# Two-block vision tower on one core: four-bit rounding split between ScalarE and VectorE, the first normalisation on VectorE, a half tile side by side, embedding chunks from two queues

### Which function is being tuned?

```python
h = patches(x) @ W.T                                   # 576 x 768 times 768 x 256
h = h + mla(layernorm(h), W_DKV, W_UK, W_UV, W_UQ, W_O)   # 16 heads of 16, causal, per image
h = h + int8_linear(layernorm(h), rhs)                 # rows and columns scaled by absmax / 127
h = h + mqa(layernorm(h), Wq, Wkv, Wo)                 # 16 heads of 64, one k and v, rope, causal
h = h + ffn(layernorm(h))                              # 256 -> 1024 -> 256
...
def fake_quant_nvfp4(x, global_scale):                 # blocks of 16
    amax = max(abs(xb)); sc = clip(amax / 6 * global_scale, 0, 448)
    dq = float8_e4m3(sc) / global_scale
    return sign(xb) * nearest([0, .5, 1, 1.5, 2, 3, 4, 6], abs(xb) / dq) * dq
ffn(x):  hidden = silu(fq(x) @ fq(gate_w).T) * (fq(x) @ fq(up_w).T);  fq(hidden) @ fq(down_w).T
```

### What was edited?

Five things change.

- Rounding to four bits has three steps: add 0x20 to the upper half of the float32 word read as a 16-bit integer, mask it, clip it. For the halves of the weights and for the hidden values the first step goes from VectorE to ScalarE as an activation with bias 32 (`whalf`, `hhalf`); VectorE does the other two (`and_clip`). For the rounding of the normalised tokens (`ln3`) all three stay on VectorE, and its first two tiles are rounded one by one instead of together.
- The first normalisation (`nm0`) goes from ScalarE to VectorE, and VectorE adds the epsilon to its variance; GpSimd does one instruction for it instead of three.
- The output projections of the half tile write their two halves of 128 columns to partitions 0 to 63 and 64 to 127 of a bank (`tokens_out`); VectorE adds them in two instructions.
- Of the six chunks of the embedding's operands, those with odd numbers are issued from ScalarE's queue.
- The lists of all engines and the numbers of idle matmuls (474 before, 440 after) are new.

```diff
+def beside(t):
+
+    return P // rows(t)
...
-FP4_TILES = ((0, 1), (2,), (3, 4))
+FP4_TILES = ((0,), (1,), (2,), (3, 4))
...
-    ctx1.2 gate.0 pT1.3 wT4.4 out1.2 wT4.5 ctx1.3 xn3.1 out1.3 out1.4 xn3.2 gate.1 gate.2 xn3.3 xn3.4 hidT.0
-    gate.3 gate.4 hidT.1 hidT.2 down.0 down.1 down.2 hidT.3 hidT.4 down.3 down.4
...
+    xn3.0 out1.2 xn3.1 gate.0 wT4.4 pT1.3 v1.3 gate.1 ctx1.3 wT4.5 out1.3 out1.4 xn3.2 gate.2 hidT.0 down.0
+    xn3.3 xn3.4 gate.3 gate.4 hidT.1 down.1 hidT.2 down.2 hidT.3 hidT.4 down.3 down.4
...
 DVE_ORDER = steps("""
-    st0.0 st0.1 st0.2 wmax.0 st0.3 wmaxT.0 st0.4 wmaxB.0 rhsT.0 wscale.0 wmax.1 wround.0 shift0.0 wmaxT.1
-    prob0.0 wround.1 wmaxB.1 shift0.1 wscale.1 deq.0 shift0.2 prob0.1 prob0.2 st1.0 wmax.2 ln1.0 st1.1 st1.2
-    st2.0 ln1.1 ln1.2 shift0.3 st2.1 q1.0 prob0.3 wmaxT.2 k1.0 wround.2 st2.2 q1.1 k1.1 st1.3 st1.4 wmaxB.2
-    wround.3 ln1.3 q1.2 ln1.4 shift1.0 k1.2 st2.3 prob1.0 wscale.2 deq.1 shift1.1 wround.4 q1.3 prob1.1 k1.3
-    st3.0 st2.4 shift1.2 prob1.2 wround.5 st3.1 k1.4 q1.4 ln3.0 shift1.3 prob1.3 hidden.0 st3.2 fp4.0 ln3.1
-    st3.3 st3.4 hidden.1 hidden.2 ln3.2 fp4.1 fp4.2 hidden.3 hidden.4 fp4.3 fp4.4 down.0 down.1 down.2 down.3
-    down.4
+    st0.0 st0.1 st0.2 wmax.0 nm0.0 nm0.1 nm0.2 st0.3 st0.4 rhsT.0 wmaxT.0 nm0.3 nm0.4 wmaxB.0 wscale.0 wmax.1
+    shift0.0 wround.0 shift0.1 prob0.0 wround.1 wmaxT.1 prob0.1 wmaxB.1 wscale.1 deq.0 shift0.2 shift0.3 prob0.2
+    prob0.3 st1.0 st1.1 wmax.2 ln1.0 st1.2 ln1.1 st2.0 st1.3 st1.4 ln1.2 st2.1 q1.0 ln1.3 k1.0 st2.2 k1.1 st2.3
+    q1.1 ln1.4 k1.2 wround.2 wround.3 q1.2 wmaxT.2 shift1.0 st2.4 prob1.0 q1.3 wmaxB.2 wscale.2 deq.1 k1.3
+    shift1.1 st3.0 prob1.1 wround.4 q1.4 shift1.2 k1.4 wround.5 ln3.0 prob1.2 st3.1 shift1.3 ln3.1 prob1.3 st3.2
+    hidden.0 hidden.1 ln3.2 fp4.0 st3.3 st3.4 hidden.2 down.0 ln3.3 fp4.1 fp4.2 hidden.3 hidden.4 fp4.3 fp4.4
+    down.1 down.2 down.3 down.4
 """)
...
         @block.sync
         def _(sp):
-            for k in range(3):
+            for k in range(0, KC, 2):
                 sp.dma_start(emb_s[:, k, :], emb[k]).then_inc(d_emb[k], 16)
             sp.dma_start(cst[:, 0:C_COS], consts[:, 0:C_COS]).then_inc(d_cst, 16)
-            for k in range(3, KC):
-                sp.dma_start(emb_s[:, k, :], emb[k]).then_inc(d_emb[k], 16)
             sp.dma_start(w_a_s[:, :], w_a).then_inc(d_w0, 16)
             sp.dma_start(wraw[0][:, :], gate_w).then_inc(d_gate, 16)
             sp.dma_start(w_o0_rhs_s[:, :], w_o0_rhs).then_inc(d_o0, 16)
...
-            sp.wait_ge(wmagic, 2)
+            sp.wait_ge(whalf, 2)
             sp.dma_start(wraw[0][:, :], down_w).then_inc(d_down, 16)
...
             for step, i in POOL_ORDER:
-                if step in ("st0", "st1", "st2", "st3"):
+                if step == "st0":
+                    pool.wait_ge(var_ready[0], i + 1)
+                    pool.tensor_tensor(rstd[:, i:i + 1], ve[:, i:i + 1], mhalf[:, i:i + 1], ALU.pow).then_inc(norm_ready[0], 1)
+                elif step in ("st1", "st2", "st3"):
                     n = int(step[2])
...
+            for k in range(1, KC, 2):
+                act.dma_start(emb_s[:, k, :], emb[k]).then_inc(d_emb[k], 16)
...
-                elif step in ("nm0", "nm1", "nm2", "nm3"):
+                elif step in ("nm1", "nm2", "nm3"):
...
+                elif step == "hhalf":
+                    n = folds(i) * 512
+                    if i >= 2:
+                        wait_job(act, "hidT", i - 2)
+                    else:
+                        wait_job(act, "wT4", (5, 3)[i])
+                    act.wait_ge(hscaled, i + 1)
+                    act.activation(wq4[i % 2][:, 0:n].bitcast(U16), top_half(hid[:, i % 2, 0:n]).bitcast(U16), ACT.Copy,
+                                   bias=32.0).then_inc(hhalf, 1)
+                elif step == "whalf":
+                    w, u = i // 2, i % 2
+                    act.wait_ge(wmuled, i + 1)
+                    if i >= 2:
+                        act.wait_ge(wquant, i - 1)
+                    act.activation(w_magic[:, u, :].bitcast(U16), top_half(wraw[w % 2][:, u * 1024:(u + 1) * 1024]).bitcast(U16), ACT.Copy,
+                                   bias=32.0).then_inc(whalf, 1)
...
             def to_grid(z, src):
 
                 yield (dve.tensor_scalar(z.bitcast(U16), src.bitcast(U16), 0x20, None, ALU.add))
+                return (yield from and_clip(z))
+
+            def and_clip(z):
+
                 yield (dve.tensor_scalar(z.bitcast(U16), z.bitcast(U16), 0xFFC0, None, ALU.bitwise_and))
                 return dve.tensor_scalar(z, z, 6.0 * TINY, -6.0 * TINY, ALU.min, ALU.max)
...
                 yield (dve.bn_stats(st[:, t, :], h[:, t, :]))
-                dve.bn_aggr(mv[:, t, :], st[:, t, :]).then_inc(var_ready[n], 1)
+                if n == 0:
+                    yield (dve.bn_aggr(mv[:, t, :], st[:, t, :]))
+                    dve.tensor_scalar(ve[:, t:t + 1], mv[:, t, 1:2], 1e-5, None, ALU.add).then_inc(var_ready[n], 1)
+                else:
+                    dve.bn_aggr(mv[:, t, :], st[:, t, :]).then_inc(var_ready[n], 1)
 
             def add_to_h(name, t):
                 r = rows(t)
                 wait_job(dve, name, t)
-                dve.tensor_tensor(h[0:r, t, :], h[0:r, t, :], bank(name, t)[0:r, 0:DIM], ALU.add).then_inc(took[name], 1)
+                n = DIM // beside(t)
+                for k in range(beside(t)):
+                    last = dve.tensor_tensor(h[0:r, t, k * n:(k + 1) * n], h[0:r, t, k * n:(k + 1) * n], bank(name, t)[k * r:(k + 1) * r, 0:n], ALU.add)
+                last.then_inc(took[name], 1)
                 wait_taken(dve, name, t)
...
                 elif step == "wround":
                     w, u = i // 2, i % 2
-                    dve.wait_ge(wmuled, i + 1)
-                    if i >= 2:
-                        dve.wait_ge(wquant, i - 1)
-                    y, z = wraw[w % 2][:, u * 1024:(u + 1) * 1024], w_magic[:, i % 2, :]
-                    (yield from to_grid(z, top_half(y))).then_inc(wmagic, 1)
+                    dve.wait_ge(whalf, i + 1)
+                    (yield from and_clip(w_magic[:, u, :])).then_inc(wmagic, 1)
...
+                elif step == "nm0":
+                    dve.wait_ge(norm_ready[0], i + 1)
+                    dve.tensor_scalar(xn[:, i, :], h[:, i, :], mv[:, i, 0:1], rstd[:, i:i + 1], ALU.subtract, ALU.mult).then_inc(xn_ready[0], 1)
...
                 elif step == "fp4":
-                    if i >= 2:
-                        wait_job(dve, "hidT", i - 2)
-                    else:
-                        wait_job(dve, "wT4", (5, 3)[i])
-                    n = folds(i) * 512
-                    dve.wait_ge(hscaled, i + 1)
-                    (yield from to_grid(wq4[i % 2][:, 0:n], top_half(hid[:, i % 2, 0:n]))).then_inc(hround, 1)
+                    dve.wait_ge(hhalf, i + 1)
+                    (yield from and_clip(wq4[i % 2][:, 0:folds(i) * 512])).then_inc(hround, 1)
...
+            def tokens_out(name, t, lhs, w, chunks):
+
+                r, n = rows(t), DIM // beside(t)
+                b = begin(name, t)
+                for c in range(chunks):
+                    for k in range(beside(t)):
+                        last = pe.matmul(b[k * r:(k + 1) * r, 0:n], lhs(c), w[:, c, k * n:(k + 1) * n], start=(c == 0), stop=(c == chunks - 1))
                 end(last, name)
...
-                    product("out0", i, r, DIM, lambda c: ctx0[:, c, tok], lambda c: w_o0_s[:, c, :], DC)
+                    tokens_out("out0", i, lambda c: ctx0[:, c, tok], w_o0_s, DC)
...
-                    product("out1", i, r, DIM, lambda c: ctx1[:, c, tok], lambda c: w_o1_s[:, c, :], IC1)
+                    tokens_out("out1", i, lambda c: ctx1[:, c, tok], w_o1_s, IC1)
```

More of the change, by code:

```diff
@@ L131 @@
 PE_ORDER = steps("""
[L132 to L136, removed]
@@ L137 @@
-    qT1.3 kT1.3 ffn0.4 pT1.1 scores1.2 xn2.4 ctx1.1 k1.4 out1.1 q1.4 kT1.4 v1.2 v1.3 qT1.4 scores1.3 pT1.2 xn3.0
-    ctx1.2 gate.0 pT1.3 wT4.4 out1.2 wT4.5 ctx1.3 xn3.1 out1.3 out1.4 xn3.2 gate.1 gate.2 xn3.3 xn3.4 hidT.0
-    gate.3 gate.4 hidT.1 hidT.2 down.0 down.1 down.2 hidT.3 hidT.4 down.3 down.4
+    embed.0 embed.3 embed.4 xn0.0 xn0.1 xn0.2 wmaxT.0 q0.0 wmaxB.0 ckv.0 xn0.3 xn0.4 k0.0 q0.1 scores0.0
+    scores0.1 ckv.1 rhsQ.0 k0.1 wmaxT.1 v0.0 scores0.2 wmaxB.1 pT0.0 pT0.1 v0.1 v0.2 scores0.3 v0.3 ctx0.0
@@ new lines @@
+    ctx0.1 pT0.2 out0.0 out0.1 pT0.3 ctx0.2 ctx0.3 out0.2 wT4.0 wT4.1 xn1.0 ffn0.0 out0.3 out0.4 xn1.1 xn2.0
+    ffn0.1 q1.0 k1.0 xn2.1 xn1.2 ffn0.2 xn1.3 qT1.0 k1.1 ffn0.3 q1.1 kT1.0 xn2.2 v1.0 k1.2 kT1.1 qT1.1 q1.2
+    xn1.4 wmaxT.2 scores1.0 kT1.2 xn2.3 qT1.2 ffn0.4 q1.3 scores1.1 pT1.0 v1.1 wmaxB.2 ctx1.0 qT1.3 k1.3 out1.0
+    xn2.4 kT1.3 q1.4 scores1.2 pT1.1 v1.2 k1.4 ctx1.1 kT1.4 qT1.4 out1.1 scores1.3 pT1.2 ctx1.2 wT4.2 wT4.3
+    xn3.0 out1.2 xn3.1 gate.0 wT4.4 pT1.3 v1.3 gate.1 ctx1.3 wT4.5 out1.3 out1.4 xn3.2 gate.2 hidT.0 down.0
@@ L147 @@
```

(42 more changed lines are left out.)

### What did one profiled run look like?

One profiled execution on the slowest core, in us unless ns is written; L12 is line 12 of the kernel. 1 busy time (PEld: TensorE's weight loads), 2 busy tenths in 40 slices (PEclk: granted clock), 3 DMA queues, 4 the chain that ended last, 5 costly groups with the idle time before them and its releaser, 6 DMA issues.

```text
span 192.2 us, 5486 instructions
## 1 busy us (share of the span) xinstructions
PE 160.7 (84%) x2301; PEld 113.6 (59%) x2301; DVE 142.6 (74%) x323; ACT 89.0 (46%) x213; POOL 78.4 (41%) x103
## 2 busy tenths in 40 slices
PE   7979899897986979999999999797999950095943
PEld 7758556565764464758757776673767440043842
DVE  0007897999988589788988639695858599999991
ACT  2114767788656163269760560349550440065021
POOL 2005546430394244993345094600160824044660
PEclk9999999999999799999999999999999997579999
DMA  3899920050000000000000000000000000000003
GB/s 109 312 427 418 416 91 3 15 210 3 0 3 5 0 3 0 0 3 3 3 2 0 3 3 0 3 5 0 0 3 0 0 3 2 0 0 0 3 18 105
DMA packets 3128, 10.47 MB, mean 54 GB/s; under 512 B 608, under 2 KB 1312, under 8 KB 2464
## 3 DMA queue, kind: packets, MB, share of 16 engines
q1 hardware_dynamic: 2816, 10.13, 13.6%
q10 hardware_dynamic: 288, 0.00, 0.1%
HBM read 9.54 MB, written 0.59 MB: 53 GB/s over the span
## 4 chain that ended last, share of the span: by engine, by line
PE 43%; DVE 27%; POOL 9%; DMA 6%; ACT 5%; issue 4%; SPq 3%; DVEq 0%
PE ring L910 13%; PE ring L930 9%; DMA wraw<-in_gate_w 6%; POOL wraw L441 3%; PE ring L1166 3%; PE S L1136 3%; DVE area_b L857 3%; DVE blk_h L676 2%; PE ring L1120 2%; POOL wq L451 2%; PE ring L903 2%; DVE wq L685 2%; PE ring L1171 2%; DVE wq L684 2%; ACT area_c L490 2%
## 5 line engine op out<-in xcount | busy, mean ns | idle before, releaser
L418 POOL TENSOR_SCALAR ve<-mv 128x1 f32<-128x1 f32 x20 | 4.9, 245 | 48.8 <-DVE mv L705 47.8
L919 PE MATMUL ring<-warm_b 128*128 128x72 bf16 x474 | 19.8, 203 | 3.0 <-DVE area_b L857 1.7
L919 PEld LDWEIGHTS ring<-warm_b 128*128 128x128 bf16 x474 | 18.1, 103 | 5.1 <-DVE area_b L857 1.9
L523 ACT ACTIVATE xn<-h,neg_mr,rstd 128x256 f32<-128x256 f32 x20 | 11.9, 601 | 17.3 <-POOL neg_mr L423 17.2
L462 POOL TENSOR_TENSOR area_b<-area_b,blk_h 128x1024 f32<-128x1024 f32 (+1 forms) x5 | 9.1, 1820 | 25.7 <-DVE blk_h L673 25.7
L930 PE MATMUL ring<-w_b_s,xnT 128*128 128x512 f32 (+1 forms) x40 | 18.2, 644 | 0.3 <-issue 0.3
L910 PE MATMUL ring<-w_o_s,area_c 128*128 128x256 f32 (+1 forms) x80 | 18.3, 383 | 0.0
L910 PEld LDWEIGHTS ring<-w_o_s,area_c 128*128 128x128 f32 (+1 forms) x80 | 14.0, 179 | 3.0 <-issue 0.3
L490 ACT ACTIVATE area_d<-ring 100x288 f32<-100x288 f32 (+2 forms) x32 | 11.8, 408 | 7.6 <-PE ring L1171 5.1
L704 DVE BATCH_NORM_STATS2 st<-h 128x6 f32<-128x256 f32 x20 | 8.5, 423 | 8.0 <-ACT h L508 7.2
L451 POOL TENSOR_TENSOR wq<-w_magic,blk_w 128x1024 bf16<-128x1024 bf16 x6 | 11.6, 1929 | 6.8 <-DVE w_magic L686 6.8
(11 more groups left out here) (177 smaller groups left out, 383.9 us busy)
## 6 DMA issues: line engine op xcount, KB each, us to landing
area_a<-in_emb SPq DMA_DIRECT2D x6, 416.0 KB, 7.9
w_b_s<-in_w_b SPq DMA_DIRECT2D x1, 1152.0 KB, 16.2
wraw<-in_gate_w SPq DMA_DIRECT2D x1, 1024.0 KB, 11.4
wraw<-in_up_w SPq DMA_DIRECT2D x1, 1024.0 KB, 13.9
w_o_s<-in_w_o SPq DMA_DIRECT2D x1, 1024.0 KB, 18.5
wraw<-in_down_w SPq DMA_DIRECT2D x1, 1024.0 KB, 5.0
w_a_s<-in_w_a SPq DMA_DIRECT2D x1, 576.0 KB, 9.6
w_o_rhs_s<-in_w_o_rhs SPq DMA_DIRECT2D x1, 512.0 KB, 12.0
```

The lines of the kernel that those rows point to most:

```text
L523: act.activation(xn[:, i, :], h[:, i, :], ACT.Identity, bias=neg_mr[:, i:i + 1], scale=rstd[:, i:i + 1]).then_inc(xn_ready[n], 1)
L919: pe.matmul(ring[begun[0] % RING][:, 0:72], warm_b[:, :], warm_b[:, 0:72], start=True, stop=True)
```

### How fast was the old version?

| | us |
|---|---|
| median of 3 runs (range) | 193.96 (192.11 to 194.06) |
| the profiled execution, its own time | 194.01 |
| its span in the profile | 192.2 |
| busy: PE | 160.7 (84%) |
| busy: VectorE (DVE) | 142.6 (74%) |
| busy: ScalarE (ACT) | 89.0 (46%) |
| busy: GpSimd (POOL) | 78.4 (41%) |
| bytes moved by DMA | 10.47 MB |

### Did it help?

Change in run time: -3.9%.

The kernel after takes 185.91 us (median of 4 runs, 185.55 to 186.2) against 193.74 us before; the ratio is 0.961, 95% interval 0.955 to 0.967. It is 7.8 us faster; forecast were 6.4 us.

What follows compares the result with a forecast made beforehand. Bound by transfers and PE until the first projections, mostly PE in the middle, VectorE from about 150 to 187 us. Sum: 193.96 - 1.5 - 1.9 - 3 = 187.6 us, 8 times in 10 between 181.5 and 194.

Steps and rivals of the forecast that it cites:

- Half steps: First rounding step moved from VectorE to ScalarE, a hop later in the chain: 3 us less, from 4.4 us on VectorE.
- Half tile: Its output projections run side by side on PE: 1.5 us less in the second block, about 0.4 us in the first.
- Head: Embedding load at the start: two issuing queues fill it sooner, ending waits of PE and VectorE; 1.5 us less.
- The order of the middle: New order of work in the middle of the kernel, taken as neutral, with no gain or loss counted.
- The rival: Strongest way to slower: late first normalisation, ScalarE's 11 us more delaying evictions, PE waits up 8 us; 196 us; slower: 0.12.
- the normalisation behind the maximum: At the start, VectorE's list puts the first normalisation behind the 2.29 us maximum that waits for the gate weights.

### Why was the prediction right in sum, and what made the gain?

Forecast were 187.6 us, from 181.5 to 194, and measured 185.91 us.

**The main cause** of the gain of 7.8 us is the pair of new lists and half steps (the first rounding step of weights and hidden values) moved to ScalarE, together about 5 us of it. The new lists without any other part took 191.84 us, 2.0 to 2.3 us less than the kernel before beside them. With only the half steps put back on VectorE the new kernel took 188.57 us, so they are worth 2.7 us, the largest single part measured. The half steps need lists that let them run ahead: all other parts with the old lists took 202.91 us, where VectorE waited 17.0 us in all for half steps that stood late in ScalarE's list, against 0.5 us in the kernel after. That holds for the one placement tried.

**Half steps: 3 us were forecast, and 2.7 us measured.** The size held, but one number under it did not. The forecast started from 4.4 us that the step takes for four large tiles of hidden values; that held a stretch of 1.7 us in one of them, and the stretch stayed, in other instructions. With the steps back on VectorE in the new lists the four take 2.7 us. Also not all of the gain lies at the end: 1.7 us come behind the last output projection, the rest ahead of it.

**Half tile: 1.9 us were forecast, and about 0.4 us is shown.** The forecast took 1.5 us for the second block and 0.4 us for the first. PE's time did fall as forecast, by 1.7 us for the last two projections, from 7.29 to 5.59 us: a row of the same form elsewhere in the kernel was a good price for PE. The step that failed was to count PE's time there as the kernel's. Before, VectorE waited 1.65 us for PE ahead of the last addition; in the new lists it works there on the second tile's hidden values and waits for nothing, so the second block gains nothing. The kernel with the half tile put back took 187.3 us, 1.4 us more, but in its profile 1.5 of the 1.9 us of delay are there before the first instruction that differs, and 0.4 us come with the first block's half tile.

**Head: 1.5 us were forecast, and none can be measured.** The head is the two issuing queues and the first normalisation on VectorE. The step that failed was to take PE's wait of 1.24 us for a chunk and VectorE's wait for the gate weights as the price of the load. The gate weights landed 1.0 us earlier, but VectorE first needs two small loads that the change had put behind three chunks in ScalarE's queue. It had them at 14.15 us instead of 7.48, and its maximum of the gate weights started only 0.6 us earlier. By the first scores the head's parts do gain 1.8 us (30.54 us, against 32.31 us with them put back), but by the first output projection that is gone: PE then ran at a granted clock of 0.66 for some 5 us, which costs it 1.7 us, and with the head put back at 1.00. Both profiles of the kernel after show that lower clock; whether the earlier start causes it stays open. With the head put back the kernel took 183.63 to 186.64 us, beside a median of 185.42 us; runs at equal clocks leave room for 1 us at most.

**The order of the middle as neutral: wrong.** The new lists, put at nothing, bring 2.0 to 2.3 us by themselves. All of it lies behind the last projection, where 38.1 us follow instead of 40.9. The likely reason: VectorE spends about 4.8 us on one tile's hidden values; in the kernel before all of the second tile's lay behind the last projections, in the new lists they lie beside PE's projections. This is not shown by itself: with that one move undone the kernel took 185.38 to 192.01 us, too wide to settle it, and three of the four runs cost less than this reason asked for.

**Luck in the sum.** The half tile and the head were put too high, the lists too low by about 2 us. These errors partly cancel, so the forecast gain of 6.4 us comes nearer to 7.8 us than its terms deserve.

**The rival** was that ScalarE, with some 11 us more work, holds up evictions until PE's waits grow by 8 us, to give 196 us. It was not the outcome: ScalarE's busy time grew by 7.9 us, and PE's idle time fell from 31.5 to 24.8 us of the span. Something near it is what the old lists with the new parts show, at 202.91 us, though there it is VectorE that waits for ScalarE. The part of it that blamed the normalisation behind the maximum was wrong: the first scores come earlier with it and the second queue, not later.

The parts put back one at a time and the lists alone account for 5.1 to 5.4 us (2.0 to 2.3 of the lists, 2.7 of the half steps, 0.4 of the half tile, nothing measurable of the head), against 7.8. Half tile and head together, with the half steps on VectorE, brought 3.3 us by the medians (191.84 to 188.57 us), which would close the sum; but the runs of one kernel differ by 0.7 to 3 us, so the remainder is not assigned to any part.

### What carries over to other kernels?

Work moved to an idle engine costs a hop, and with engines that work off lists in order the hop stays cheap (0.5 us of waits here, against 17.0) if the giver puts other work between and the taker does the step early; move the work and re-order both lists together. When the end of a kernel is bound by one engine, look for a piece of its work that can lie under another engine's last long stretch, even if the first engine loses no work by it; but then time saved on that other engine may no longer count. Before a wait for a transfer is counted as gain, ask what the waiting engine would be bound by without it, and before large loads go to another queue, look for small ones that would then stand behind them. And when one part is put back, compare the two profiles up to the first instruction that differs: a delay that is there already belongs to the runs, not to the part.

### What did the runs show of the hardware?

A VectorE instruction of 0.43 us took 2.03 us where it met a GpSimd instruction. The kernel after, at the end:

```profile
160.69 0.42 DVE L715 TENSOR_SCALAR wq<-wq 128x1024 uint16<-128x1024 uint16 x1
160.85 2.04 POOL L480 TENSOR_TENSOR wq<-wq,blk_h 128x1024 bf16<-128x1024 bf16 x1 [5.03 <-DVE wq L716]
...
161.15 2.03 DVE L716 TENSOR_SCALAR wq<-wq 128x1024 bf16<-128x1024 bf16 x1
```

The clip begins while GpSimd multiplies and ends 0.29 us behind it, at 163.18 against 162.89 us. The Trainium skill (SBUF — State Buffer, section SBUF: two separate sides) says that GpSimd and VectorE, for some of VectorE's instructions, share a pair of ports which the first to start holds for its whole instruction; the times of these rows agree. So an instruction taken off VectorE there does not take the stretch with it. Before, the VectorE instructions that met one of GpSimd behind the last projection and took over 1 us by it were a scale (1.47 us), a first rounding step (2.41), two masks (1.16 and 1.90); after, they are a scale (1.12), two clips (2.03 and 1.15) and a mask (1.68).

The granted clock differed between runs of one kernel: the kernel after took 185.0 us at a mean of 0.972 and 186.2 us at 0.954, so that differences of 1 us between single runs say little here. Where a stretch of low clock lay differed too: it was 0.67 from 60 to 65 us in the kernel before, 0.66 from 50 to 55 us in both profiles of the kernel after, 0.66 from 20 to 25 us with the half steps put back, and 1.00 in all three stretches with the head put back.
